# A recommendation tower: the last tile's gathers regrouped by quarters of the batch tile, and a new order of steps

**Profile.** How to read it: one execution, slowest core, us unless ns; L and a number is a source line. 1 busy time by engine, 2 the same in 40 slices (tenths; PEclk the granted TensorE clock), 3 DMA queues, 4 the chain that set the end, 5 groups by cost and what they waited for, 6 DMA issues and landing times.

```text
span 114.7 us, 3649 instructions
## 1 busy us (share of the span) xinstructions
PE 91.5 (80%) x1622; PEld 84.5 (74%) x1622; DVE 71.1 (62%) x120; ACT 52.5 (46%) x74; POOL 66.1 (58%) x74
## 2 busy tenths in 40 slices
PE   0404999869567599998997899999998689995981
PEld 0303999768556599897995799999987579894880
DVE  5599999999999999999999288000003300007030
ACT  4246526964577214943455050644705547410230
POOL 2777767776777777677777776776777000000000
PEclk9999999999999999999999999999999999999999
DMA  3998566275677696454212212221222000000000
GB/s 46 249 249 210 130 190 213 66 219 133 179 220 223 197 294 224 146 137 138 70 49 51 69 51 51 53 61 46 51 69 54 23 0 6 6 6 0 6 0 1
DMA packets 5976, 12.00 MB, mean 105 GB/s; under 512 B 1948, under 2 KB 2972, under 8 KB 5960
## 3 DMA queue, kind: packets, MB, share of 16 engines
q1 hardware_dynamic: 3784, 7.30, 22.9%
q0 software_dynamic: 2176, 4.46, 15.0%
HBM read 11.75 MB, written 0.00 MB: 102 GB/s over the span
## 4 chain that ended last, share of the span: by engine, by line
PE 55%; DVE 30%; issue 5%; DMA 4%; ACT 3%; SPq 1%; ACTq 0%
DVE one_hot L542 19%; PE gram_ps L371 10%; PE pick_ps L347 9%; PE pick_ps L352 8%; DVE table_lo L548 8%; PE mlp_ps L392 7%; PE mlp_ps L436 7%; PE turn_ps L308 5%; DMA table<-tbl 4%; PE mlp_ps L388 3%; DVE pairs L571 2%; PE mlp_ps L407 1%; PE turn_ps L421 1%; PE mlp_ps L443 1%; ACT embT L476 1%
## 5 line engine op out<-in xcount | busy, mean ns | idle before, releaser
L288 POOL DMA_INDIRECT emb<-tbl,row_ids x68 | 65.5, 963 | 21.8 <-issue 19.8
L542 DVE TENSOR_SCALAR one_hot<-ids_ps,chunk_rows 125x512 fp32r<-125x512 f32 x72 | 48.6, 749 | 1.4 <-PE ids_ps L321 1.4
L571 DVE STREAM_TRANSPOSE pairs<-gram_ps 128x128 f32<-128x128 f32 (+1 forms) x28 | 8.6, 308 | 33.0 <-PE gram_ps L371 32.2
L455 ACT COPY embT<-turn_ps 128x512 f32<-128x512 f32 (+1 forms) x20 | 21.0, 1049 | 13.3 <-PE turn_ps L308 13.2
L347 PE MATMUL pick_ps<-one_hot,table_hi 125*128 125x256 f32 x112 | 20.0, 304 | 0.6 <-ACT embT L476 0.6
L352 PE MATMUL pick_ps<-one_hot,table_lo 125*128 125x256 f32 x112 | 19.0, 294 | 1.3 <-DVE table_lo L548 1.2
L352 PEld LDWEIGHTS pick_ps<-one_hot,table_lo 125*128 125x128 f32 x112 | 16.2, 201 | 1.7 <-DVE table_lo L548 1.7
L347 PEld LDWEIGHTS pick_ps<-one_hot,table_hi 125*128 125x128 f32 x112 | 16.4, 204 | 0.9 <-ACT embT L476 0.8
L463 ACT CAST table_hi<-table 125x1024 fp32r<-125x1024 f32 x10 | 10.7, 1071 | 7.7 <-DMA table<-tbl 7.7
L371 PE MATMUL gram_ps<-embT 128*26 128x26 f32 x1024 | 13.0, 191 | 1.3 <-issue 1.1
L371 PEld LDWEIGHTS gram_ps<-embT 128*26 128x26 f32 x1024 | 10.8, 103 | 3.9 <-issue 2.2
(11 more groups left out here) (56 smaller groups left out, 65.3 us busy)
## 6 DMA issues: line engine op xcount, KB each, us to landing
table<-tbl SPq DMA_DIRECT2D x10, 448.0 KB
w_sb<-w SPq DMA_DIRECT2D x7, 256.0 KB
emb<-tbl,row_ids POOLq DMA_INDIRECT x68, 3.2
table<-tbl SPq DMA_DIRECT2D x10, 52.0 KB
dense_sb<-dense SPq DMA_DIRECT2D x1, 256.0 KB, 5.8
row_ids<-ids_rows SPq DMA_DIRECT2D x1, 52.0 KB, 1.8
col_ids<-ids_cols SPq DMA_DIRECT2D x1, 20.0 KB
small_sb<-small SPq DMA_DIRECT2D x1, 4.0 KB, 5.8
```

Source lines behind the costliest of these rows:

```text
L288: pool.indirect_dma_start(emb[:, x % EMB_RING, f - f0], None, tables[f - 1], bass.IndirectOffsetOnAxis(ap=row_ids[:, t, f - 1:f], axis=0)) ...
L455: nc.scalar.copy(embT[:, t * P:(t + 1) * P, f0:f1].rearrange("p b f -> p f b"), turn_ps[:, 0:(f1 - f0) * P].rearrange("p (f b) -> p f b", ...
L542: last = nc.vector.tensor_scalar(one_hot[0:PR, k % HOT_RING, c], ids_ps[j % 2][0:PR], chunk_rows[0:PR, at:at + 1], None, ALU.is_equal)
L571: nc.vector.transpose(dst, rows).then_inc(folded, 1)
```

**Old kernel.**

- time, median of 3: 117.3 us (116.44 to 118.02)
- profiled execution: 116.52 us, its span 114.7 us
- TensorE busy: 91.5 us, 80%
- VectorE busy: 71.1 us, 62%; without a break from 4.6 to 63.8 us
- ScalarE busy: 52.5 us, 46%
- GpSimd busy: 66.1 us, 68 gathers from 2.9 to 88.8 us
- TensorE busy, 40.30 to 60.40 us: 19.48 of 20.10 us
- TensorE busy, 77.90 to 93.10 us: 13.14 of 15.20 us
- TensorE busy, 93.10 to 103.30 us: 10.16 of 10.20 us
- granted TensorE clock: 1.00 in every stretch

**Computes.**

```python
e = jnp.stack([tbl_0[ids[:, 0]], ..., tbl_25[ids[:, 25]]], axis=1)        # 512 x 26 x 128
combined = jnp.concatenate([dense[:, None, :], e], axis=1)               # 512 x 27 x 128
inter = jnp.einsum('bfd,bgd->bfg', combined, combined)
z = jnp.concatenate([dense, inter[:, iu, ju]], axis=1)                   # iu, ju: pairs f < g
h = jnp.concatenate([z, dense], axis=1)                                  # 512 x 607
h = relu(h @ W_top1 + b_top1)                                            # 512
h = relu(h @ W_top2 + b_top2)                                            # 256
y = h @ W_top3
```

**Patch.** In the last tile (TAIL) a gather no longer brings one feature of 128 samples. It brings four features of 32 samples, from one tensor in which the 16 always gathered tables stand one below the other; the row numbers are ids plus the first row of the table, added by VectorE. So a turn completes all gathered features of 32 samples, and each gram quarter waits for its own turn alone. Features have a new order in embT (PLACE), with the gathered ones ahead, and there are 18 turns where there were 20. The three orders are new.

```diff
+ALWAYS_GATHERED = [table for table in range(TABLES) if table not in LOADS]
+AT = ALWAYS_GATHERED + [table for table in reversed(LOADS) if table not in LOADS[:2 * len(EARLY)]] + LOADS[:2 * len(EARLY)]
+PLACE = {table: n + 1 for n, table in enumerate(AT)}
...
-TURNS = [(t, f0, f1) for t in range(TILES) for f0, f1 in feature_groups(t)]
+TURNS = [(t, f0, f1) for t in range(TAIL) for f0, f1 in feature_groups(t)]
+TURNS += [(TAIL, s * TURN, (s + 1) * TURN) for s in range(SUBS)]
...
 PE_ORDER = """
-    ids0 ids1 dense ids2 pick0a turn0 pick0b turn1 ids3 pick1a turn2 pick1b ids4 pick2a turn3 pick2b turn4
-    ids5 pick3a turn5 pick3b ids6 pick4a turn6 gram0 pick4b ids7 gram1 turn7 gram2 pick5a gram3 pick5b ids8
-    turn8 pick6a turn9 pick6b cols0 gram4 gram5 turn10 gram6 first0 gram7 first1 turn11 first2 pick7a cols1
-    first3 pick7b turn12 second0 second1 pick8a turn13 third0 pick8b first4 turn14 first5 gram8 first6 gram9
-    first7 gram10 turn15 gram11 second2 turn16 second3 cols2 third1 turn17 first8 turn18 first9 first10 turn19
-    first11 gram12 second4 gram13 second5 gram14 third2 gram15 taildense cols3 tailfirst0 tailfirst1
-    tailfirst2 second6 second7 third3
+    ids0 ids1 dense pick0a ids2 turn0 pick0b turn1 pick1a ids3 pick1b turn2 pick2a ids4 turn3 pick2b turn4
+    pick3a turn5 pick3b ids5 gram0 pick4a ids6 pick4b turn6 gram1 gram2 pick5a turn7 pick5b turn8 ids7 gram3
+    pick6a turn9 ids8 pick6b cols0 gram4 gram5 turn10 gram6 first0 gram7 first1 turn11 first2 pick7a first3
+    cols1 pick7b second0 turn12 second1 pick8a turn13 third0 pick8b first4 turn14 first5 gram8 first6 gram9
+    turn15 first7 gram10 gram11 second2 turn16 second3 gram12 cols2 third1 gram13 first8 gram14 first9 turn17
+    first10 first11 gram15 second4 second5 cols3 third2 taildense tailfirst0 tailfirst1 tailfirst2 second6
+    second7 third3
 """.split()
 ACT_ORDER = """
-    split0 split1 dense split2 turn0 pick0 split3 turn1 split4 turn2 pick1 split5 turn3 split6 pick2 turn4
-    split7 turn5 pick3 turn6 pick4 split8 turn7 split9 pick5 turn8 turn9 pick6 cols0 turn10 first0 turn11
-    cols1 first1 pick7 second0 turn12 second1 turn13 third0 pick8 turn14 first2 first3 turn15 second2 turn16
-    second3 cols2 third1 turn17 turn18 first4 turn19 first5 second4 second5 third2 cols3 first6 second6 third3
+    split0 split1 dense split2 turn0 pick0 split3 turn1 split4 pick1 turn2 split5 split6 turn3 turn4 pick2
+    split7 turn5 pick3 pick4 turn6 split8 split9 turn7 pick5 turn8 turn9 pick6 cols0 turn10 first0 turn11
+    first1 cols1 pick7 turn12 second1 second0 turn13 third0 pick8 turn14 first2 turn15 first3 second2 turn16
+    second3 cols2 third1 first4 turn17 first5 second4 second5 cols3 third2 first6 second6 third3
 """.split()
 DVE_ORDER = """
-    hot0 rest0 hot1 rest1 hot2 rest2 hot3 hot4 rest3 hot5 rest4 hot6 rest5 hot7 rest6 hot8 rest7 hot9 hot10
-    hot11 hot12 rest8 hot13 fold0 hot14 rest9 hot15 weights hot16 fold1 hot17 fold2 fold3 tailfirst tailsecond
+    hot0 rest0 hot1 rest1 hot2 rest2 hot3 rest3 hot4 rest4 hot5 rest5 hot6 rest6 hot7 rest7 hot8 hot9 hot10
+    hot11 hot12 rest8 hot13 fold0 rest9 hot14 weights hot15 fold1 hot16 hot17 fold2 fold3 tailfirst tailsecond
 """.split()
...
+                if t == TAIL and f0 == 0:
+                    pool.wait_ge(tail_ids_set, 1)
                 for f in range(f0, f1):
-                    pool.indirect_dma_start(
-                        emb[:, x % EMB_RING, f - f0], None, tables[f - 1],
-                        bass.IndirectOffsetOnAxis(ap=row_ids[:, t, f - 1:f], axis=0)).then_inc(rows_in[x], 16)
+                    if t == TAIL:
+                        rows, ids = tail_rows, tail_ids[:, f:f + 1]
+                    else:
+                        rows, ids = tables[AT[f - 1]], row_ids[:, t * TABLES + f - 1:t * TABLES + f]
+                    pool.indirect_dma_start(emb[:, x % EMB_RING, f - f0], None, rows,
+                                            bass.IndirectOffsetOnAxis(ap=ids, axis=0)).then_inc(rows_in[x], 16)
...
+                if t == TAIL:
+                    pe.wait_ge(turned_out, TURNED_BY[TAIL - 1] + quarter + 1)
+                elif quarter == 0:
+                    pe.wait_ge(turned_out, TURNED_BY[t])
                 if quarter == 0:
-                    pe.wait_ge(turned_out, TURNED_BY[t])
...
+                if t == TAIL:
+
+                    cols = embT[:, t * P:(t + 1) * P, 1:1 + TAIL_FEATS].rearrange("p (q s r) f -> p s q r f", q=QUADS, s=SUBS)
+                    nc.scalar.copy(cols[:, f0 // TURN], turn_ps[:].rearrange("p (f q r) -> p q r f", f=TAIL_FEATS, q=QUADS)
+                                   ).then_inc(turned_out, 1)
+                    return
...
+            dve.wait_ge(row_ids_in, 16)
+            nc.vector.tensor_tensor(tail_ids[:], row_ids[:, ID_COLS:ID_COLS + TAIL_FEATS], row_ids[:, ID_COLS + TAIL_FEATS:],
+                                    ALU.add).then_inc(tail_ids_set, 1)
...
+    tail_rows = dram("tail_rows", np.concatenate([np.asarray(inputs[f"tbl_{i}"]) for i in ALWAYS_GATHERED]))
```

More of the change, by code:

```diff
@@ L46 @@
 EMB_RING = 7
+ALWAYS_GATHERED = [table for table in range(TABLES) if table not in LOADS]
+AT = ALWAYS_GATHERED + [table for table in reversed(LOADS) if table not in LOADS[:2 * len(EARLY)]] + LOADS[:2 * len(EARLY)]
+PLACE = {table: n + 1 for n, table in enumerate(AT)}
+SUBS = 4
+SUB = P // SUBS
+TAIL_FEATS = len(ALWAYS_GATHERED)
+assert TAIL_FEATS == TURN * SUBS and P == TURN * SUB
+ID_COLS = TAIL * TABLES
 def jobs_of_tile(tile):
@@ L53, in feature_groups @@
 def feature_groups(tile):
-    picked = {table + 1 for j in jobs_of_tile(tile) for table in JOBS[j][0]}
+    picked = {PLACE[table] for j in jobs_of_tile(tile) for table in JOBS[j][0]}
     groups = []
@@ L69, in table_runs @@
     for n, table in enumerate(tables):
-        if runs and tables[n - 1] + 1 == table:
+        if runs and PLACE[tables[n - 1]] + 1 == PLACE[table]:
             runs[-1] = (runs[-1][0], runs[-1][1] + 1)
@@ L107, in pair_slots @@
                 assert slots[at + slope * k + f] is None
-                slots[at + slope * k + f] = f * (FEATS - 1) - f * (f - 1) // 2 + g - f - 1
+                i, j = sorted(0 if place == 0 else AT[place - 1] + 1 for place in (f, g))
+                slots[at + slope * k + f] = i * (FEATS - 1) - i * (i - 1) // 2 + j - i - 1
     return slots
 PE_ORDER = """
-    ids0 ids1 dense ids2 pick0a turn0 pick0b turn1 ids3 pick1a turn2 pick1b ids4 pick2a turn3 pick2b turn4
-    ids5 pick3a turn5 pick3b ids6 pick4a turn6 gram0 pick4b ids7 gram1 turn7 gram2 pick5a gram3 pick5b ids8
@@ L140, in run, with dlrm_program @@
                     *(["ab".index(number[-1])] if number[-1:] in ("a", "b") and number else []))
-def dlrm_program(nc, dense, ids_rows, ids_cols, tables, w1, w2, small, out):
+def dlrm_program(nc, dense, ids_rows, ids_cols, tables, tail_rows, w1, w2, small, out):
     with ExitStack() as ctx:
@@ L152, in sem @@
             return ctx.enter_context(nc.semaphore(name))
-        row_ids = sb("row_ids", [P, TILES, TABLES], I32)
+        row_ids = sb("row_ids", [P, ID_COLS + 2 * TAIL_FEATS], I32)
+        tail_ids = sb("tail_ids", [P, TAIL_FEATS], I32)
         col_ids = sb("col_ids", [NLOADS, BATCH], I32)
@@ L204, in dlrm_program @@
         row_ids_in = sem("row_ids_in")
+        tail_ids_set = sem("tail_ids_set")
         col_ids_in = sem("col_ids_in")
@@ L473, in pick @@
                 for n, count in table_runs(job_tables):
-                    f0 = job_tables[n] + 1
+                    f0 = PLACE[job_tables[n]]
                     src = pick_bank[j][:, n * JOB_COLS:(n + count) * JOB_COLS]
@@ L623 @@
     ids = np.asarray(inputs["ids"])
-    ids_rows = dram("ids_rows", ids.reshape(TILES, P, TABLES).transpose(1, 0, 2))
+    first_rows = np.cumsum([0] + [inputs[f"tbl_{i}"].shape[0] for i in ALWAYS_GATHERED])[:-1].astype(np.int32)
+    tail = ids[TAIL * P:, ALWAYS_GATHERED].reshape(QUADS, SUBS, SUB // QUADS, SUBS, TURN).transpose(4, 0, 2, 1, 3)
+    starts = np.broadcast_to(first_rows.reshape(SUBS, TURN).T[:, None, None, None], tail.shape)
+    ids_rows = dram("ids_rows", np.concatenate([
+        ids[:TAIL * P, AT].reshape(TAIL, P, TABLES).transpose(1, 0, 2).reshape(P, ID_COLS),
+        tail.reshape(P, TAIL_FEATS), starts.reshape(P, TAIL_FEATS)], axis=1))
     ids_cols = dram("ids_cols", ids[:, LOADS].T)
@@ L638 @@
     y = nc.dram_tensor("y", (P, TILES), F32, kind="ExternalOutput").ap()
-    dlrm_program(nc, dense, ids_rows, ids_cols, tables, w1, w2, small, y)
+    dlrm_program(nc, dense, ids_rows, ids_cols, tables, tail_rows, w1, w2, small, y)
     result = run_bass_kernel_spmd(nc, [arrays], core_ids=[0])
```

**Predicted.** TensorE was taken to bound the kernel from about 40 us, so only waits could go: 1.2 early, 0.7 around tile 2's column transposes, 1.2 at the end, sum 3.1, less 0.4, giving 114.6 us against 117.3, range 112.8 to 116.6.

**Outcome.** The edit saved 2.9% of the run time.

The changed kernel takes 113.92 us (median of 4 runs, 113.56 to 114.30) against 117.55 us for the kernel before beside it: 0.9705 of before, 95% interval 0.9623 to 0.9787. Measured once more beside the experiments it came to 0.9659 (0.9582 to 0.9736). The profiled execution took 113.60 us, its span 111.8 us where it was 114.7.

A forecast was written before the change was run, and what follows sets the result against it.

The forecast's parts named there:

- TensorE bounds the kernel from 40 us on: From about 40 us to the end: TensorE sets the time, busy 10.16 of 10.20 us before the last gram quarter ends.
- less waiting for low parts and one-hots: Early part: TensorE's waits of 1.16 us for table_lo and 0.94 us for one_hot partly filled, about 1.2 us gained.
- the rival: Early gain lost again as TensorE waits for VectorE's one-hots: 115.6 us, no change by 2%; within 2% had chance 0.44.
- the id spread put behind the first gram and half a pick: Early part: ids6 behind gram0 and half of pick4a helps fill waits with later work, within the 1.2 us early gain.
- the other half of the same sentence: Early part: each low part made right after its one-hot, sharing the 1.2 us early gain with the move of ids6.
- The 0.4 us that the prediction took off: Taken off the summed gain for tighter hand-overs: TensorE meets ScalarE's 1.19 us turn copies sooner; 0.4 us.
- The end of the order: Tail: second4, second5, third2 fill the fold wait, but the stretch after cols3 grows to about 2.2 us; 1.2 us gained.
- the first tail gram can stand there now: Around tile 2's column transposes: a gram needing only its own gather quarter fills waits of 0.41 and 0.37 us; 0.7 us less.

**Why the prediction was right.**

The prediction was 114.6 us, 2.7 us less than before; measured were 113.92 us, 3.6 us less by the medians and 2.9 us by the spans. The direction and the main causes were right. Two sizes were not, two steps failed, and part of the closeness is luck, as what they missed was made up elsewhere.

**Main cause: TensorE bounds the kernel from 40 us on, and the new order lets it get through the stretch ahead of that, and its first part, with less waiting.** The prediction said 1.2 us, from less waiting for low parts and one-hots. In the profiles of before and after, the first column transposes begin at 58.85 and 57.43 us, 1.42 us apart, and over all profiles the old and new early orders are 1.9 us apart. With the early order alone put back, the kernel took 0.992 of before instead of 0.966 to 0.9705. So the term was too small. Of the 1.42 us, 0.93 were there when the last picks of the first tile ended: up to there TensorE had stood 4.60 us instead of 5.72, as VectorE made each low part right behind its one-hot and had the last one needed there ready at 36.41 us instead of 37.59. Another 0.61 us came later, mainly a 0.59 us wait for ScalarE's copy ahead of a pick, which the prediction had not seen. From there TensorE kept the lead to the end of tile 1's second layer (1.43 us at 90 us); the rival, that VectorE would take it back, did not happen.

**A step that failed: the id spread put behind the first gram and half a pick, to fill a 0.94 us wait for a one-hot.** The id spread no longer waits. But the gram that now stands there waits 1.07 us for ScalarE's copy of the last picks, which took from 38.20 to 39.37 us. So this move gave nothing, 0.12 us of the 0.93 were lost again, and the early gain came of the other half of the same sentence, the earlier low parts. The 0.4 us that the prediction took off for tighter hand-overs between TensorE and ScalarE has its example here, though with a copy of picks and not of turns.

**The end of the order: right in its size.** The prediction said that 2.7 us of tile 2's layers would run in the wait for the folds and 1.5 us come back between the last column transposes and the first tail layer-1 matmul, 1.2 us net. The idle part of the fold wait went from 1.37 to 0.49 us, the stretch behind it from 0.74 to 2.15 us (predicted 2.2), and the lead grew from 1.52 to 2.83 us there: 1.3 us. What it left out is the price ahead of this place, in the next step.

**The other step that failed: "the first tail gram can stand there now ...: 0.7 us less".** The gram did cover the two waits around the tile-2 column transposes (0.41 and 0.37 us). But in the next gram a pause of 0.91 us opened that before did not have. Between the end of tile 1's second layer and the end of the last gram, before took 11.79 us, of which 2.72 are the work that moved; that leaves 9.07, against 8.98 in after. So 0.09 us came of the 0.7, although this stretch also has four row transposes fewer (0.44 us), which stand earlier now. The early gram is not what brings the pause: with the old gathers, where no gram can stand there, moving the layers out from between the grams brought pauses of 1.02 and 1.95 us. The prediction counted TensorE's work and its waits on other engines, and no pause of its own; the profile of before had two such pauses (1.13 and 1.32 us), called "issue", which the prediction read over.

**What the gathers are for.** The regrouped gathers with the old orders took 1.001 of before. The new orders with the old gathers took 0.981, both together 0.966 to 0.9705. So the gathers do nothing measurable alone and some 1 us on top of the orders (the intervals of the two, 0.971 to 0.991 and 0.958 to 0.974, just overlap). The end order put into the kernel before, without them, gained nothing (1.003): its four last grams then stand in a row, and in that row TensorE paused for 1.95 us. The time from the end of tile 1's second layer to the first tail layer-1 matmul shows it in one execution of each kernel:

| kernel | us |
|---|---|
| before | 14.97 |
| before with the end order alone | 15.42 |
| old gathers, new orders | 15.41 |
| regrouped gathers, old orders | 13.99 |
| regrouped gathers, new early order, old tail order | 15.08, of which 1.11 a wait for a gather |
| after, two executions | 13.57 and 13.40 |

So the end order gains only with the regrouped gathers, and there 0.4 to 0.6 us (from 13.99). The kernels with these gathers have the four row transposes ahead of the stretch, which is 0.44 us of their advantage and no gain of the whole. Between the old gathers with the new orders (15.41) and after (13.57) the traces give three parts: these transposes, 1.20 us of waits for ScalarE's copies around the column and row transposes (0.41, 0.37 and 0.42), and only 0.11 us of pauses (1.02 against 0.91). So it is the waits on ScalarE, more than the pauses, that the gathers save there; no run takes one of these parts away alone.

**The 1.90 us wait for a one-hot at 25 us** was not in the prediction. It came in a stretch where VectorE set the pace, and the clock fell behind it; see the last section.

**What to carry to other kernels.**

When one engine is busy from some point to the end, the gain lies in what lets it reach that point earlier and in what fills its last waits; steps with slack belong behind every wait for the slower engine. Work whose inputs are grouped so that it can begin in quarters is worth having only when the order uses it: change both, and time each alone, as a part that gains nothing alone may carry another. Read the "issue" gaps of an engine as part of its price: many short instructions in a row cost more than their busy time. But look first at what the step waits for in the program, as such a gap can also be a wait for another engine (1.07 us ahead of the first gram here). And when a wait is to be filled with a later step, ask what that step itself waits for.

**What the hardware showed that was not expected.**

**Pauses behind instruction packets.** In the eight profiled executions TensorE stopped 22 times for 0.17 to 1.95 us, inside a gram or in the layer-2 matmuls just behind one, where the profile shows nothing that it waited for: two or three times in each. Each time one packet of the instruction queue had started on the DMA engines 2.2 to 2.8 us before TensorE went on. In after, one such packet lies between 85 and 86 us (pause 86.33 to 87.80) and one between 90 and 91 us (pause 91.98 to 92.89); in the kernel with the four grams in a row one between 98 and 99 us (pause 98.94 to 100.89). The DMA view of after, 90 to 91 us (queue, kind: packets, MB, share):

```profile
q8 instruction: 1, 0.02, 6.5%
```

The page of after has 13 such packets and 0.21 MB, 16 KB each, for TensorE's 1622 matmuls and 1622 weight loads: 250 instructions a packet. The pauses vary between two executions of the same kernel: 0.53, 1.47 and 0.91 us in one of after, 0.71, 1.11 and 0.74 in the other. A gram issues its 64 matmuls and 64 weight loads in 0.66 us, so two grams use up 256 instructions in 1.3 us, where a layer's 8 matmuls with their loads take 1.09 us. That TensorE waits for the block that the packet brings is the likely reading, argued from these times; no run took the fetch away. The Trainium skill, Runtime: NRT & Kernel Launch, Instruction fetch mechanics, states that instructions come in blocks of 16 KiB, 256 instructions each, which agrees with the 16 KB a packet; it also calls the cost of crossing a block mostly hidden, and where grams stand close together the trace shows up to 1.95 us in the open.

**What a fall of the clock costs depends on what waits for TensorE.** After the 1.90 us without work, the granted clock of after fell to its lower level, 1.2 GHz of 2.4, for most of the 3.5 us from 27 us. Windows of after (length, busy us and instructions of PE, PEld, DVE, ACT and POOL, granted clock, DMA share, GB/s):

```profile
25.00:27.00 2.00, 0.10 (x2) 0.00 (x1) 2.00 (x4) 1.00 (x2) 1.39 (x3) 1.00 0.84 229
27.00:30.50 3.50, 3.50 (x18) 3.50 (x19) 3.50 (x5) 1.44 (x2) 2.58 (x4) 0.58 0.67 178
30.50:34.00 3.50, 3.00 (x24) 2.80 (x22) 3.50 (x6) 2.11 (x3) 2.79 (x3) 0.94 0.64 192
```

VectorE was busy without a break there, and TensorE stood again for 1.03 us at 33.5 us, so most of the fall was taken up. Not all of it: the chain that ended last runs from 27.00 to 32.57 us through TensorE, then through two copies and a cast of ScalarE, to VectorE, which had to wait; and TensorE waited a little for VectorE behind that.

```profile
35.19 1.22 DVE L582 TENSOR_TENSOR table_lo<-table,table_hi 125x1024 fp32r<-125x1024 f32 x1 [0.71 <-ACT table_hi L494]
41.74 0.74 PE L369 MATMUL pick_ps<-one_hot,table_hi 125*128 125x256 f32 x4 [0.15 <-DVE one_hot L576]
```

This early fall is there in all four profiled executions with the new early order and in none of the four with the old one. No run took it away alone. An idle stretch need not bring it: through the 1.95 us pause of the kernel with the four grams in a row, from 98.94 us on, and in the 4 us behind it, the granted clock stayed at 1.00. In the profiled execution of the kernel with the old early order the same fall came late, behind a pause of 1.22 us (windows, same columns):

```profile
93.00:95.50 2.50, 1.28 (x68) 1.12 (x69) 0.00 (x0) 0.54 (x2) 0.00 (x0) 1.00 0.00 0
95.50:99.00 3.50, 3.50 (x77) 3.22 (x77) 0.00 (x0) 0.00 (x0) 0.00 (x0) 0.55 0.02 5
```

The steps from the end of gram13 to the start of gram15 took 6.46 us (95.31 to 101.77) where after took 5.06 (93.22 to 98.28), at the full clock: 1.4 us, on the chain.

**A copy's price hangs on how it writes.** ScalarE's copy of one turn, 128 x 512 f32 from PSUM, in after (timeline of ScalarE):

```profile
75.67 1.21 ACT L486 COPY embT<-turn_ps 128x512 f32<-128x512 f32 x1 [1.66 <-PE turn_ps L330]
...
89.21 0.60 ACT L483 COPY embT<-turn_ps 128x512 f32<-128x512 f32 x1
```

The first writes single elements 108 bytes apart (27 features of 4 bytes), the second, in the last tile, runs of 16 elements in a row, although it reads PSUM in steps of 128 bytes: half the time for the same elements. The Trainium skill, SBUF — State Buffer, Door 1: The DMA port swizzle, states lines of 16 bytes in SBUF, with a penalty for each access that goes to a new one; by that rule the order of the write is what counts, and 0.60 against 1.21 us agrees; no run changed the order of the write alone. The kernel gained little from it here: with the regrouped gathers alone the 0.41 us wait for such a copy ahead of the column transposes was gone, and the time did not change (1.001).
